# Half of the q and k projections moved from the projection stage into the attention's S^T ring

### What is the reference?

```python
x = x + attn_a(layernorm(x)); x = x + ffn(layernorm(x))
x = x + attn_b(layernorm(x)); x = x + ffn(layernorm(x))

def attn(x):                                  # 16 heads of 16 channels
    q, k, v = (split_heads(x @ W.T) for W in (Wq, Wk, Wv))
    sim = einsum('bhid,bhjd->bhij', q, k) / sqrt(16)   # causal mask
    p = exp(sim - max(sim))
    return merge_heads((p / (sum(p) [+ exp(denom_bias)])) @ v) @ Wo.T
```

### Which lines change?

The last 16 projection blocks leave the first stage. The attention makes one of them after each of the steps 8, 13, ..., 83: two matmuls into a slot of the S^T ring, a scaled copy by ScalarE, then GpSimd makes the high and the low part and stores them with three DMAs. The transposed x (`xlnT`) stays allocated, and the q and k of quads 1 and 3 lie in its memory; so quad 1 is loaded after the last block. The rows of -1/M_SCALE are copied from the first k instead of from a tile that GpSimd fills. In layer a the scaling and splitting of phi now follows v without projection blocks between. The core of the diff:

```diff
-        JOBS = 2 * DC * HALVES
+        JOBS = 2 * HALVES
...
             for j in range(JOBS):
-                if early is not None and j == JOBS // 2:
-                    sp.wait_ge(filled, DC * GROUPS)
-                    sp.dma_start(phi, early.phi.rearrange("(c p) e -> p c e", p=P)).then_inc(phi_loaded, 16)
...
                                  cut[:, j % CUTS, part, :]).then_inc(stored[j % CUTS], 16)
             if early is not None:
+                sp.wait_ge(filled, DC * GROUPS)
+                sp.dma_start(phi, early.phi.rearrange("(c p) e -> p c e", p=P)).then_inc(phi_loaded, 16)
                 for part, cut_done in enumerate((phi_high, phi_low)):
...
                 project(2 * g + 1)
             values()
-            for n in range(BLOCKS, 2 * BLOCKS):
-                project(n)
-                if early is not None and n == BLOCKS + 3:
-                    pe.wait_ge(v_kept, T)
-                    scales.gather(pe, m, ps[:, 7 * BANK:7 * BANK + P], chain, gathered)
...
+            if early is not None:
+                pe.wait_ge(v_kept, T)
+                scales.gather(pe, m, ps[:, 7 * BANK:7 * BANK + P], chain, gathered)
 
...
                                ACT.Copy).then_inc(v_kept, 1)
-            for n in range(BLOCKS, 2 * BLOCKS):
-                make_high(n)
...
             for s in stored:
-                pool.wait_ge(s, 48 * (JOBS // 2 // CUTS))
+                pool.wait_ge(s, 48 * (JOBS // CUTS))
...
             make_low(BLOCKS - 1)
             if early is not None:
                 fold_phi()
-            for n in range(BLOCKS, 2 * BLOCKS):
-                make_low(n)
-                if early is None:
-                    continue
-                if n == BLOCKS + 4:
-                    scale_phi()
-                    phi_highs(0)
-                if n == BLOCKS + 6:
-                    phi_highs(1)
-                if n == BLOCKS + 8:
-                    phi_lows(0)
-                if n == BLOCKS + 10:
-                    phi_lows(1)
+                scale_phi()
+                for c in range(DC):
+                    phi_highs(c)
+                for c in range(DC):
+                    phi_lows(c)
...
+BLOCK_AFTER = {8 + 5 * j: j for j in range(2 * G)}
+ENTRIES = [what for s in range(NS) for what in [("X", s, i) for i in range(4)] + [("Q", BLOCK_AFTER.get(s))] * (s in BLOCK_AFTER)]
+ENTRY_AT = {what: n for n, what in enumerate(ENTRIES)}
+STEP_ENTRY = [ENTRY_AT["X", s, 3] + 1 for s in range(NS)]
...
+LOAD_AFTER = max(u for u in range(NU) if ITEM_STEP["M", u] <= max(BLOCK_AFTER))
...
+        second = xlnT[:, :, :].rearrange("p c n -> p (c n)").bitcast(F16).rearrange("p (i n) -> p i n", i=4)
+        q = [first_q, [second[:, j, :] for j in range(2)]]
+        k = [first_k, [second[:, 2 + j, :] for j in range(2)]]
+        w = [sb(f"w{i}", [P, DC, P]) for i in range(2)]
+        projected, cut = sb("projected", [P, 2, BANK]), sb("cut", [P, 2, BANK], F16)
...
-            sp.wait_ge(set_up, 1)
-            for j in range(2):
-                for r in (ROWS, 64 + ROWS):
-                    sp.dma_start(k[1][j][r:r + 3, :], minus[:, :]).then_inc(minus_placed, 16)
-            waiting = [(quad, h) for quad in range(1, QUADS) for h in range(4)]
+            for i, wi in enumerate((wq, wk)):
+                sp.dma_start(w[i][:, :, :], wi.rearrange("(c p) o -> p c o", p=P)[:, :, P:2 * P]).then_inc(w_loaded, 16)
+            waiting = [(quad, h) for quad in range(2, QUADS) for h in range(4)]
             for u in range(NU):
                 place(u)
+                if u == LOAD_AFTER:
+                    sp.wait_ge(st_ready, ENTRY_AT["Q", 2 * G - 1] + 1)
+                    for j in range(2):
+                        for r in (ROWS, 64 + ROWS):
+                            sp.dma_start(k[1][j][r:r + 3, :], first_k[j][r:r + 3, :]).then_inc(minus_placed, 16)
+                    for h in range(4):
+                        load(1, h)
...
                 over = FIRST_STEP[G * (quad - 1)]
-                if (u >= 2 if quad == 1 else ITEM_STEP["M", u] >= over):
-                    if h == 0 and quad >= 2:
-                        sp.wait_ge(st_ready, 4 * over)
+                if ITEM_STEP["M", u] >= over:
+                    if h == 0:
+                        sp.wait_ge(st_ready, STEP_ENTRY[over - 1])
+                        sp.wait_ge(b_stored, 48 * 2 * G)
                     load(quad, h)
...
-            pool.memset(minus[:, :], -1.0 / M_SCALE).then_inc(set_up, 1)
+            def cut_block(j):
+
+                g, i = divmod(j, 2)
+                pool.wait_ge(pt_ready, ENTRY_AT["Q", j] + 1)
+                wait(pool, b_stored, 48 * j)
+                pool.tensor_copy(cut[:, 0, :], projected[:, j % 2, :]).then_inc(b_cut, 1)
+                pool.wait_ge(b_cut, 2 * j + 1)
+                pool.tensor_tensor(cut[:, 1, :], projected[:, j % 2, :], cut[:, 0, :], ALU.subtract).then_inc(b_cut, 1)
+                pool.wait_ge(b_cut, 2 * j + 2)
+                for copy, part in enumerate(((0, 0, 1), (0, 1, 0))[i]):
+                    pool.dma_start((parts_q, parts_k)[i][copy, P:2 * P, g * BANK:(g + 1) * BANK], cut[:, part, :]).then_inc(b_stored, 16)
...
+                    done += 1
+                if s - 1 in BLOCK_AFTER:
+                    cut_block(BLOCK_AFTER[s - 1])
...
+            def block_q(j, c):
+
+                g, i = divmod(j, 2)
+                n = ENTRY_AT["Q", j]
+                at = ST + (n % ST_RING) * BANK
+                if c == 0:
+                    if j == 0:
+                        pe.wait_ge(w_loaded, 32)
+                    wait(pe, pt_ready, n - ST_RING + 1)
+                mm = pe.matmul(ps[:, at:at + BANK], w[i][:, c, :], xlnT[:, c, g * BANK:(g + 1) * BANK], start=(c == 0), stop=(c == DC - 1))
+                if c == DC - 1:
+                    mm.then_inc(st_ready, 1)
...
+                if s in BLOCK_AFTER:
+                    block_q(BLOCK_AFTER[s], 0)
+                    block_q(BLOCK_AFTER[s], 1)
                 if s:
                     p_v(s - 1, 0)
...
-                for i in range(4):
-                    if i == 2 and s - 1 in FIRST_STEP[1:]:
-                        copy_out(FIRST_STEP.index(s - 1) - 1)
-                    n, width = 4 * s + i, step_width(s)
-                    at = ST + (n % ST_RING) * BANK
+            for n, what in enumerate(ENTRIES):
+                at = ST + (n % ST_RING) * BANK
+                if what[0] == "Q":
+                    j = what[1]
+                    wait(act, b_cut, 2 * (j - 1))
                     act.wait_ge(st_ready, n + 1)
-                    act.activation(pt[:, s % PT_RING, i, 0:width], ps[:, at:at + width], ACT.Exp,
-                                   scale=unscale).then_inc(pt_ready, 1)
+                    act.activation(projected[:, j % 2, :], ps[:, at:at + BANK], ACT.Copy,
+                                   scale=m.qk_scale[:, 2 * layer + j % 2:2 * layer + j % 2 + 1]).then_inc(pt_ready, 1)
+                    continue
+                _, s, i = what
+                if i == 0:
+                    wait(act, pv_done, s - PT_RING + 1)
+                if i == 2 and s - 1 in FIRST_STEP[1:]:
+                    copy_out(FIRST_STEP.index(s - 1) - 1)
+                width = step_width(s)
+                act.wait_ge(st_ready, n + 1)
+                act.activation(pt[:, s % PT_RING, i, 0:width], ps[:, at:at + width], ACT.Exp,
+                               scale=unscale).then_inc(pt_ready, 1)
...
-                with nc.sbuf_tensor(f"{tag}_xlnT", [P, DC, N], F32) as xlnT:
-                    norm_and_project(nc, m, ps, f"{tag}_qkv", m.area, xlnT, v, layer, wq, wk, wv, parts_q, parts_k, first_q, first_k, early)
-                attention(nc, m, ps, f"{tag}_att", layer, v, m.area, parts_q, parts_k, denom_bias, first_q, first_k)
+                xlnT = kept.enter_context(nc.sbuf_tensor(f"{tag}_xlnT", [P, DC, N], F32))
+                norm_and_project(nc, m, ps, f"{tag}_qkv", m.area, xlnT, v, layer, wq, wk, wv, parts_q, parts_k, first_q, first_k, early)
+                attention(nc, m, ps, f"{tag}_att", layer, v, m.area, parts_q, parts_k, denom_bias, first_q, first_k, xlnT, wq, wk)
```

More of the change, by code:

```diff
@@ L628, with attention @@
 PLACED = 8
-def attention(nc, m, ps, tag, layer, v, attn, parts_q, parts_k, denom_bias, first_q, first_k):
+LOAD_AFTER = max(u for u in range(NU) if ITEM_STEP["M", u] <= max(BLOCK_AFTER))
+def attention(nc, m, ps, tag, layer, v, attn, parts_q, parts_k, denom_bias, first_q, first_k, xlnT, wq, wk):
     with phase_of(nc, tag) as (ctx, sem, sb):
-        q = [first_q, [sb(f"q1{j}", [P, N], F16) for j in range(2)]]
-        k = [first_k, [sb(f"k1{j}", [P, N], F16) for j in range(2)]]
+        second = xlnT[:, :, :].rearrange("p c n -> p (c n)").bitcast(F16).rearrange("p (i n) -> p i n", i=4)
[3 more added lines that the diff above has]
+        projected, cut = sb("projected", [P, 2, BANK]), sb("cut", [P, 2, BANK], F16)
```

(39 more changed lines are left out.)

### What did one profiled run look like?

How to read it: one execution, slowest core, us unless ns; L and a number is a source line. 1 busy time by engine, 2 the same in 40 slices (tenths; PEclk the granted TensorE clock), 3 DMA queues, 4 the chain that set the end, 5 groups by cost and what they waited for, 6 DMA issues and landing times. The chain is left out here.

```text
span 4593.2 us, 95010 instructions
## 1 busy us (share of the span) xinstructions
PE 4221.9 (92%) x39150; PEld 1880.7 (41%) x39150; DVE 4025.9 (88%) x5557; ACT 3227.8 (70%) x6013; POOL 860.0 (19%) x966
## 2 busy tenths in 40 slices
PE   7699999999999799979997999999999997999799
PEld 4222222322222466548762222223222225656587
DVE  5799999999988699859948999999999877988699
ACT  3377898889999455535544788987889994555454
POOL 2100000100001477710001000011000012777000
PEclk9699999999999899989997999999999998999899
DMA  7100000000000022273141000000000001223631
GB/s 177 69 15 9 2 16 16 9 16 9 2 2 2 28 101 92 88 266 129 56 119 35 21 3 2 16 16 9 15 9 2 2 2 42 103 89 113 227 147 75
DMA packets 96665, 246.75 MB, mean 54 GB/s; under 512 B 14820, under 2 KB 59188, under 8 KB 87860
## 3 DMA queue, kind: packets, MB, share of 16 engines
q1 hardware_dynamic: 91464, 234.10, 13.9%
q0 software_dynamic: 4768, 6.59, 1.1%
HBM read 140.81 MB, written 98.58 MB: 52 GB/s over the span
## 5 line engine op out<-in xcount | busy, mean ns | idle before, releaser
L860 ACT ACTIVATE b_att_pt<-ps 128x512 f32<-128x512 f32 (+3 forms) x2304 | 1145.4, 561 | 212.1 <-PE ps L792 183.8
L860 ACT ACTIVATE a_att_pt<-ps 128x512 f32<-128x512 f32 (+3 forms) x2304 | 1145.1, 561 | 210.1 <-PE ps L792 181.2
L915 DVE TENSOR_REDUCE b_att_mx<-ps 128x2 f32<-128x1024 f32 (+3 forms) x1040 | 1146.1, 1164 | 87.0 <-PE ps L756 74.6
L915 DVE TENSOR_REDUCE a_att_mx<-ps 128x2 f32<-128x1024 f32 (+3 forms) x1040 | 1145.7, 1163 | 85.6 <-PE ps L756 72.8
L811 PE MATMUL ps<-a_att_pt,a_v 128*17 128x256 f32 (+1 forms) x8704 | 673.7, 382 | 10.6 <-ACT a_att_osb L847 9.7
L811 PE MATMUL ps<-b_att_pt,b_v 128*17 128x256 f32 (+1 forms) x8704 | 672.5, 381 | 10.5 <-ACT b_att_osb L847 9.8
L792 PE MATMUL ps<-a_q,a_k 51*128 51x512 f16 (+3 forms) x1152 | 364.4, 371 | 0.2 <-ACT a_att_pt L860 0.2
L792 PE MATMUL ps<-b_q,b_k 51*128 51x512 f16 (+3 forms) x1152 | 363.7, 370 | 0.5 <-ACT b_att_pt L860 0.4
L756 PE MATMUL ps<-a_k,a_q 48*128 48x512 f16 (+3 forms) x1152 | 298.4, 384 | 47.8 <-DVE a_att_mx L915 38.8
L756 PE MATMUL ps<-b_k,b_q 48*128 48x512 f16 (+3 forms) x1152 | 296.6, 381 | 47.2 <-DVE b_att_mx L915 38.6
L792 PE MATMUL ps<-b_att_q,b_att_k 51*128 51x512 f16 (+3 forms) x1152 | 331.8, 365 | 1.3 <-ACT b_att_pt L860 0.8
(11 more groups left out here) (351 smaller groups left out, 6768.4 us busy)
## 6 DMA issues: line engine op xcount, KB each, us to landing
logits_kept<-f_disp_kept SPq DMA_DIRECT2D x64, 512.0 KB, 2.6
logits_kept<-g_disp_kept SPq DMA_DIRECT2D x64, 512.0 KB, 2.6
f_xtok<-logits_kept SPq DMA_DIRECT2D x10, 2048.0 KB, 7.9
g_xtok<-logits_kept SPq DMA_DIRECT2D x10, 2048.0 KB
f_xlnT<-in_expert_w SPq DMA_DIRECT2D x64, 256.0 KB, 5.2
g_xlnT<-in_expert_w SPq DMA_DIRECT2D x64, 256.0 KB
f_phi<-logits_kept SPq DMA_DIRECT2D x6, 2048.0 KB, 8.3
g_phi<-logits_kept SPq DMA_DIRECT2D x6, 2048.0 KB
```

What stands on the lines that cost most here:

```text
L860: act.activation(pt[:, s % PT_RING, i, 0:width], ps[:, at:at + width], ACT.Exp, scale=unscale).then_inc(pt_ready, 1)
L915: dve.tensor_reduce(mx[u % 2][:, h:h + 2, t, c], both, AX.X, ALU.max).then_inc(ring_read, 1)
```

### How fast was the old version?

| | |
|---|---|
| time, median of 3 runs | 4586.99 us (4584.14 to 4587.77) |
| profiled execution: time, span | 4594.89 us, 4593.2 us |
| PE busy | 4221.9 us, 92% |
| DVE busy | 4025.9 us, 88% |
| ACT busy | 3227.8 us, 70% |
| POOL busy | 860.0 us, 19% |
| mean granted clock of TensorE | 0.965 |

### What was expected?

The prediction took the late blocks on TensorE to bound the end of the first stage, and TensorE to have room in the attention. Removal gave -60 us and the moved blocks +43, so -17: about 4570 us, range 4550 to 4592.

### Faster or slower?

About level: a run takes 0.38% more time than it did.

| | before | changed |
|---|---|---|
| time, median of 6 runs each | 4586.36 us (4576.02 to 4590.12) | 4602.76 us (4595.72 to 4607.19) |
| ratio | | 1.0038, 95% interval 1.0026 to 1.0050 |
| span of the profiled execution | 4593.2 us | 4599.4 us |

What follows compares the result with a forecast made beforehand.

Steps and rivals of the forecast that it cites:

- The removed work lies on the path: End of the first stage: 16 late blocks run with nothing beside them on TensorE; removing them gains about 60 us together.
- Part of a block is hidden in TensorE's idle time: Attention steps 8 to 83: a block costs 1.25 us of its 1.73, 43 us for both layers.
- GpSimd has time for the cutting and the stores: Attention: GpSimd's cutting and three stores, some 4 us a block, fit between the diagonal steps that need its masks.
- The fill of GpSimd ahead of the attention: Ahead of the attention: GpSimd's 3.50 us fill goes too, worth about 2 us.
- The slower side: Attention: VectorE starves and masks wait; 2.2 us each over 32 blocks, 70 us, 4598 us; slower by over 0.2%: 0.12.

### Why was the prediction wrong?

**What happened.** The kernel took 4602.76 us, against 4586.36 before and a forecast of 4570 (4550 to 4592). Two terms of the forecast failed. The blocks moved into the attention cost nearly their whole TensorE time there, 1.62 us of 1.73 each, and the stage that they left could not shrink by as much as forecast, 43.9 us in place of 60, since GpSimd's loads of q and k, which had run in the shadow of the blocks, now end it. From a second profile of the kernel before and that of the changed kernel, in us (the attention starts with VectorE's first instruction of it; the last block stands behind step 83):

| | layer a: before, changed | layer b: before, changed | change |
|---|---|---|---|
| last copy of v to the start of the attention | 43.1, 28.8 | 34.2, 10.1 | -38.4 |
| start of the attention to the first exponential | 28.7, 25.7 | 26.4, 23.9 | -5.5 |
| first exponential to step 90 | 260.8, 285.8 | 257.7, 285.5 | +52.8 |
| sum | | | +8.9 |

The forecast of -17 us was off by 16 us in the gain and by 10 us in the cost; that makes +9. The measured difference is 16.4 us (12 to 23 by its interval), and the other 7.5 us are not in these stretches of these two profiles. Stretches at half clock fall differently from one execution to the next: a further 3.5 us came behind step 90 of layer a, where both kernels run the same steps, with 10.2 us at half clock in the changed kernel and none in the other. In layer b, too, the changed kernel spent 58.0 us at half clock between the last copy of v and step 90 and the other 47.8, so a little of the 52.8 us is the clock's. The six timed runs of the changed kernel had mean granted clocks of 0.965 to 0.968, thirteen of the kernel before 0.967 to 0.972; why the changed one gets less, and whether that is all of the 7.5 us, was not settled.

**The removed work lies on the path: right, but its end was put in the wrong place.** The prediction took the attention to start 2.5 us after the last copy of v in layer b, and right after the work on phi in layer a, for a gain of 60 us with what follows. The traces give 43.9. The step that failed is the wait that ends the stage: the loads were given no term. GpSimd loads q and k of the first four heads (3.1 MB in eight DMAs) when their last parts are stored, and the stage's barrier waits for the landing. From first to last packet these DMAs need 43 us in layer a and 28 us in layer b. Before, late blocks ran on for longer than that; after, the loads are the last to end, at 120.4 and 2404.9 us, and the attention starts 2.6 us later both times. With half of these loads taken away (and q and k of the other heads filled with zeros) the wait behind the last copy of v in layer b fell from 10.1 us to 1.0, and in layer a from 17 us behind phi to 1.5. That kernel as a whole took 4592.29 us, 10.5 us less than the changed one, although its fills made the first stage 6 to 8 us longer in each layer. The kernel before had shown the last packet at 119.2 us in layer a, 7 us behind the 112 us that was forecast for the start of the attention, and at 2395.8 us in layer b, 3 us behind the 2392.5 forecast. With 2.6 us more for the barrier, starts near 121.8 and 2398.4 us could have been read off, an estimate of 41 us for the gain ahead of the attention; the second profile and the changed one give 38.4.

The Trainium skill, in "DMA: Bandwidth & Descriptors", section "Why a DMA increments its semaphore by 16 and not by 1", says that a DMA is spread over the largest number of engines, up to 16, that divides the slowest dimension of both its sides. Each of these loads reads three copies and writes 48 rows, which makes three engines by that rule. The trace agrees where the DMAs go one behind the other: while the changed kernel's SyncE queue loads the next heads with the same shape (first row: window in us, busy us of TensorE, its weight loads, VectorE, ScalarE and GpSimd, clock, share of the 16 DMA engines, GB/s), the share is 0.20 at 76 GB/s, three engines' worth. It is not what holds GpSimd's eight loads, which are in flight together (second row): they keep all 16 engines busy, a share of 1.01, and yet move only 141 GB/s. Why a packet takes longer there was not settled.

```profile
430.00:450.00 20.00, 18.80 (x191) 5.23 (x188) 18.27 (x17) 15.18 (x30) 0.63 (x1) 0.94 0.20 76
2382.00:2396.00 14.00, 14.00 (x67) 12.32 (x66) 0.00 (x0) 6.16 (x16) 0.00 (x0) 1.00 1.01 141
```

**Part of a block is hidden in TensorE's idle time: wrong, and the larger error in kind.** The prediction read TensorE as 91% busy in the attention steps that take the blocks, took the 9% as room, and put a block at 1.25 us of its 1.73. (It had five steps at 13 us with 11.9 of TensorE; they take 13.8 with 12.5, which changes its lower bound of 1.0 us a block by 0.1.) A block costs 1.62 us: steps 30 to 60 of layer a, with six blocks, take 92.6 us in place of 82.9. With the blocks' matmuls made 16 tokens wide in place of 512 they take 84.4 us, so 1.37 of the 1.62 us is TensorE's width; the whole kernel then took 4550.99 us, 51.8 less. Over both layers, with the start at half clock, the blocks cost 53 us where 43 were forecast. The idle time was there, and more than it seemed: with VectorE's maxima over half the columns the kernel before ran steps 30 to 60 in 69.9 us instead of 82.9. But TensorE idled because VectorE sets the pace, and the ring between them holds two pairs of scores. TensorE can't run ahead before a block, so VectorE runs dry during it (1.26 us at the block shown, 9 us over six), and VectorE, busy 96% of the time (79.9 of 82.9 us), has next to no room to catch up: the steps between two blocks are as long as before to 0.0 to 0.3 us. Cutting the block in two pieces changed nothing (92.5 us for the steps in place of 92.6): the first piece of 1.12 us already left VectorE idle for 0.94 us. And where VectorE was relieved, TensorE became full (80.6 of 81.1 us) and a block cost 1.87 us. In neither state is there a place for it. That VectorE would starve behind the burst stood in the prediction as what would make the kernel slower; it was given, together with waiting masks, a chance of 0.12.

The Trainium skill, in "Perfetto Trace Analysis", section "Identifying the Most-Contended Engine", warns that matmul busy time is a poor measure of how near TensorE is to its limit, because pipelined matmuls look smaller in a trace. Here the measure erred the other way: the same matmuls of steps 30 to 60 show 75.07 us busy when VectorE holds them up and 69.42 us when it doesn't.

**GpSimd has time for the cutting and the stores: right.** A block keeps it for about 4 us, no product with v waited for a mask in the attention of layer a up to 420 us, and with the matmuls made narrow (16 tokens) and all of its work kept, a block costs 0.25 us.

**The fill of GpSimd ahead of the attention: right.** In the changed kernel, without it, the first exponential comes 3.0 and 2.5 us sooner after the start of the attention; 2 were forecast for one layer. VectorE's copy of the mask had taken 2.72 us beside the fill and takes 0.13 us without it.

**The slower side was priced near what came, by luck.** It was told as 2.2 us a block with masks that wait, ending at 4598 us; the kernel came to 4602.76 by another way: 1.62 us a block, no waiting masks, and 16 us less gain at the start.

### What carries over to other kernels?

When work is taken off the end of a stage, list everything that ran beside it, transfers above all, and read when each would end by itself: if the last of them ends behind the work that is left, it is the new end. Idle time of an engine in a loop that another engine paces is room only as far as the buffer between them holds work ahead; here, with a ring of two slots, a burst of 1.7 us held up the pacing engine at once, and at most 0.3 us of it came back. To price such a burst, start from its full length, and test the claim of room by relieving the pacing engine, not by shares of busy time.

### What did the runs show of the hardware?

- Beside a fill by GpSimd some of VectorE's work is slower: four float32 tensor_scalar from SBUF to SBUF took 8.86 us beside fills of 3.5 us each and 2.13 us with only the tail of one beside them, and a small bfloat16 copy 2.72 us in place of 0.13; statistics of the same tiles were not slowed (1.37 to 1.41 us). The Trainium skill, in "GPSIMD Engine Reference", section "8. Key points", states that GpSimd shares its SBUF interfaces with VectorE, with contention for VectorE's instructions in a two-port mode or with two SBUF inputs. That some operations were slowed and others not fits this; in which mode they ran no trace here shows.
- GpSimd's cast, subtraction and masks in the attention stood beside VectorE's maxima, which read PSUM, at little cost: VectorE's busy time for the 74 maxima of the steps 30 to 60 and what goes with them is 79.94 us before and 80.70 us changed.
- A 3.1 MB load on GpSimd's queue in eight DMAs took 28 us in layer b, with packets of 8 KB at 0.8 us each; in layer a, beside the loading of phi, 43 us with packets of 1.25 us. Packets of the same size on SyncE's queue in the attention took 0.31 us (median), with three DMA engines' worth at work.
